# GpSimd's key mask and name scatters, ScalarE's value copy and router exponential: a new order in a fused attention and expert kernel

**Profile.** The page is one execution under the profiler, slowest core; times in us unless marked ns, Lnnn a source line. Parts: engine busy times, 40 slices in busy tenths (PEclk is TensorE's granted clock), DMA queues, the critical chain, the costliest instruction groups (busy, mean ns, idle before and its releaser), DMA issues.

```text
span 519.0 us, 17014 instructions
## 1 busy us (share of the span) xinstructions
PE 468.0 (90%) x4854; PEld 409.4 (79%) x4855; DVE 353.9 (68%) x1108; ACT 313.2 (60%) x1450; POOL 321.4 (62%) x686
## 2 busy tenths in 40 slices
PE   2899999999899999999999997968789999999991
PEld 2788878888788787887887876857689999999991
DVE  2668999999999999999999997553233434343431
ACT  1578889888788888888897887233123232333230
POOL 4366477676776776776776785464645555555631
PEclk9999999999999999999999999999999999999998
DMA  7155465312112112112121146467778888888810
GB/s 226 34 176 207 140 179 175 75 43 68 57 41 66 55 41 81 41 44 77 42 53 52 57 149 198 122 195 239 254 229 258 294 259 277 274 281 263 247 60 1
DMA packets 37905, 73.05 MB, mean 141 GB/s; under 512 B 12762, under 2 KB 21472, under 8 KB 37857
## 3 DMA queue, kind: packets, MB, share of 16 engines
q1 hardware_dynamic: 24752, 32.13, 20.2%
q10 hardware_dynamic: 6048, 23.54, 14.1%
q0 software_dynamic: 7056, 16.79, 10.2%
HBM read 59.06 MB, written 15.07 MB: 143 GB/s over the span
## 4 chain that ended last, share of the span: by engine, by line
PE 59%; ACT 12%; issue 9%; DVE 8%; POOL 5%; another core or an unknown queue 2%; DMA 2%; ACTq 1%; POOLq 1%; DVEq 0%
PE bank L1292 14%; PE bank L1302 14%; PE bank L1402 8%; ACT arena L742 7%; PE bank L1333 6%; PE bank L1341 5%; PE bank L1392 3%; PE bank L1467 3%; DVE negmax L962 2%; PE bank L1279 2%; ACT arena L768 2%; DMA arena<-bd_column 2%; POOL token_names L506 2%; POOL arena L515 1%
## 5 line engine op out<-in xcount | busy, mean ns | idle before, releaser
L742 ACT ACTIVATE arena<-bank,negmax 128x128 f32<-128x128 f32 x512 | 179.5, 403 | 19.0 <-DVE negmax L962 19.0
L742 ACT ACTIVATION_READ_ACCUMULATOR arena<-bank,negmax 128x1 f32 x512 | 124.4, 243 | 0.0
L726 ACT ACTIVATE hid_t<-bank,w_ring 128x128 f32<-128x128 f32 x180 | 51.4, 368 | 120.2 <-PE bank L1292 81.0
L1292 PE MATMUL bank<-g_xt,w_ring 128*128 128x128 f32 x720 | 89.7, 279 | 5.6 <-DVE g_xt L935 4.3
L1302 PE MATMUL bank<-W,hid_t 128*128 x360 | 86.0, 382 | 7.2 <-DVE g_out L951 4.5
L962 DVE TENSOR_REDUCE negmax<-bank 128x4 f32<-128x512 f32 x128 | 84.6, 682 | 11.1 <-PE bank L1325 10.1
L1292 PEld LDWEIGHTS bank<-g_xt,w_ring 128*128 128x128 f32 x720 | 86.0, 195 | 7.2 <-issue 6.8
L1402 PE MATMUL bank<-arena 128*128 128x128 f32 x512 | 73.0, 287 | 9.8 <-DMA arena<-wk 6.3
L951 DVE SCALAR_TENSOR_TENSOR g_out<-bank,g_name,g_out 128x256 f32<-128x256 f32 x45 | 21.8, 484 | 87.7 <-PE bank L1302 78.8
L1333 PE MATMUL bank<-C,arena 128*128 128x128 f32 x512 | 77.1, 273 | 3.1 <-ACT arena L742 1.4
L1302 PEld LDWEIGHTS bank<-W,hid_t 128*128 128x128 f32 x360 | 64.9, 190 | 16.0 <-issue 9.0
(11 more groups left out here) (149 smaller groups left out, 758.5 us busy)
## 6 DMA issues: line engine op xcount, KB each, us to landing
w_ring<-w1b ACTq DMA_DIRECT2D x35, 642.0 KB
token_rows<-rows SPq DMA_DIRECT2D x32, 256.0 KB, 2.2
W<-w SPq DMA_DIRECT2D x14, 512.0 KB, 4.8
w_ring<-w1b SPq DMA_DIRECT2D x10, 642.0 KB
arena<-x SPq DMA_DIRECT2D x32, 128.0 KB, 2.1
arena<-ctxt SPq DMA_DIRECT2D x31, 128.0 KB, 2.1
slot_names<-token_names SPq DMA_DIRECT2D x45, 1.0 KB
g_rows<-token_rows,fetch_idx POOLq DMA_INDIRECT x45
```

Source lines behind the costliest of these rows:

```text
L726: ins = act.activation(hid_t[:, RING[k], ch, :], hid_bank[k][:, ch * P:(ch + 1) * P], ACT.Gelu, bias=w_ring[:, k, B1_AT + ch:B1_AT + ch + 1])
L742: ins = act.activation(probs[:, q, v, :], bank[q][:, v * P:(v + 1) * P], ACT.Exp, bias=negmax[:, b.par, h:h + 1], accum_out=rsum[:, b.par, ...
L1292: ins = pe.matmul(hid_bank[r][:, f * P:(f + 1) * P], w_ring[:, r, at:at + P], g_xt[:, RING[r], ch, :], start=(ch == 0), stop=(ch == DC - 1))
```

**Starting point.**

- median of 3 runs: 519.7 us (518.74 to 519.96)
- the profiled execution's own time: 520.83 us
- its span in the trace: 519.0 us
- mean granted TensorE clock: 0.992
- TensorE matmul busy: 468.0 us (90%)
- VectorE busy: 353.9 us (68%)
- ScalarE busy: 313.2 us (60%)
- GpSimd busy: 321.4 us (62%)
- 60 to 330 us (270 us): TensorE, VectorE busy: 253.2, 243.9 us
- 60 to 330 us (270 us): ScalarE, GpSimd busy: 223.4, 191.0 us

**Computes.**

```python
def flamingo(x, ctx):
    q = layernorm(x) @ wq.T + bq            # split into 16 heads
    k = ctx @ wk.T + bk;  v = ctx @ wv.T + bv
    attn = softmax(q @ k.T / sqrt(16) + causal_mask)
    x = x + tanh(g_xattn) * ((attn @ v) @ wd.T + bd)
    h = layernorm(x)
    logits = h @ router_w
    expert = argmax(logits);  weight = softmax(logits)[expert]
    hid = gelu(h @ w1[expert] + b1[expert])
    return x + tanh(g_ffn) * weight * (hid @ w2[expert] + b2[expert])
```

**Change tried.** Five things change. GpSimd's step takes the given logits right behind the replication, splits the inverse standard deviation into its addition and its power, interleaves the two of a step, and runs `mask_keys` ahead of the residual, the logits and the names; the second name scatter of a pair moves to the end of the following step. ScalarE copies the values (`spread_values`) ahead of rows and keys, and takes the router's exponential one step later, ahead of the attention's exponentials. The bias of queries and keys has a semaphore of its own. The router's weights are folded in bank 7 and no longer in bank 5, and with this some waits of the first steps move. In step 33 the first two row fetches stand ahead of the residual.

```diff
--- before.py
+++ after.py
@@ -259,6 +259,7 @@
 
         gates_loaded = sem("gates_loaded")
         small_loaded = sem("small_loaded")
+        bqk_loaded = sem("bqk_loaded")
         ident_loaded = sem("ident_loaded")
         consts_loaded = sem("consts_loaded")
         q_w_loaded = sem("q_w_loaded")
@@ -495,9 +496,12 @@
                 if not isinstance(value, int):
                     pool.sem_inc(pool_waits, 1)
 
-            def inverse_std(b, var, rs, counter, done_):
+            def guarded(b, var, rs, counter):
 
                 pool.tensor_scalar(rs[:, b.slot, 0:1], var, EPS, None, ALU.add).then_inc(counter, 1)
+
+            def inverse_std(b, rs, counter, done_):
+
                 hold(counter, b.n + 1)
                 pool.tensor_tensor(rs[:, b.slot, 1:2], rs[:, b.slot, 0:1], half[:, :], ALU.pow).then_inc(done_, 1)
 
@@ -559,7 +563,8 @@
             def row_scale(h):
 
                 hold(moments2_ready, h.n + 1)
-                inverse_std(h, moments2[:, h.slot, 1:2], rstd2, rstd2_step, rstd2_ready)
+                guarded(h, moments2[:, h.slot, 1:2], rstd2, rstd2_step)
+                inverse_std(h, rstd2, rstd2_step, rstd2_ready)
 
             def given_logits(c):
 
@@ -571,10 +576,13 @@
                 hold(given_step, c.n + 1)
                 pool.tensor_tensor(given[:, c.slot, :], from_mean[:, 0, :], rw_bias[:, :], ALU.add).then_inc(given_ready, 1)
 
-            def finish_logits(h):
+            def centre(h):
 
                 pool.tensor_scalar(from_mean[:, 1, :], rw_sum[:, :], moments2[:, h.slot, 0:1], None,
                                    ALU.mult).then_inc(centre_ready, 1)
+
+            def finish_logits(h):
+
                 hold(logits_summed, h.n + 1)
                 hold(centre_ready, h.n + 1)
                 pool.tensor_tensor(centred[:, :], summed[:, h.slot, :], from_mean[:, 1, :],
@@ -601,23 +609,35 @@
 
                     hold(mixed_done, t.n - 4)
                     replicate(c)
-                if h.ok():
-                    row_scale(h)
-                if a1.ok():
-
-                    hold(moments_ready, a1.n + 1)
-                    inverse_std(a1, moments[:, a1.slot, 1:2], rstd, rstd_step, rstd_ready)
-                if c.ok():
                     if c.static and c.n == 0:
                         pool.wait_ge(router_ready, 1)
                     given_logits(c)
+                if h.ok():
+                    hold(moments2_ready, h.n + 1)
+                    guarded(h, moments2[:, h.slot, 1:2], rstd2, rstd2_step)
+                if a1.ok():
+                    hold(moments_ready, a1.n + 1)
+                    guarded(a1, moments[:, a1.slot, 1:2], rstd, rstd_step)
+                if h.ok():
+                    centre(h)
+                if a1.ok():
+                    inverse_std(a1, rstd, rstd_step, rstd_ready)
+                if h.ok():
+                    inverse_std(h, rstd2, rstd2_step, rstd2_ready)
                 if t.static and t.n == 1:
                     blank_out()
                 first = a2.static and a2.n == 0
                 if first:
                     pool.wait_ge(ident_loaded, 16)
+                if a2.ok():
                     mask_keys(a2)
+                if first:
                     pool.wait_ge(resid_bias_ready, 1)
+                if t.static and t.n == 33:
+                    for r in range(4):
+                        pool.wait_ge(row_stored[r], 16 * (EARLY_BATCHES // 4))
+                    fetch(0, 0, 0, early_rows)
+                    fetch(1, 1, 0, early_rows)
                 if a2.ok():
 
                     hold(x_loaded[a2.slot], (a2.round + 1) * 16)
@@ -630,15 +650,10 @@
 
                     name_pair(g)
                     scatter_name(g.back(1))
-                if t.static and t.n == 33:
-                    for r in range(4):
-                        pool.wait_ge(row_stored[r], 16 * (EARLY_BATCHES // 4))
-                    fetch(0, 0, 0, early_rows)
-                    fetch(1, 1, 0, early_rows)
-                if a2.ok() and not first:
-                    mask_keys(a2)
-                if g.ok() and g.par == 1:
-                    scatter_name(g)
+                    if t.static and t.n == 30:
+                        scatter_name(g)
+                if g.back(1).ok() and g.par == 0 and not (t.static and t.n == 31):
+                    scatter_name(g.back(1))
                 if t.static and t.n == 4:
                     pool.wait_ge(consts_loaded, 16)
                     write_blanks()
@@ -700,7 +715,7 @@
             act.dma_start(gate_raw[:, :], gates.to_broadcast([P, 2])).then_inc(gates_loaded, 16)
             act.dma_start(c_in[:, 0, :, :].rearrange("p c s -> p (c s)"), ctxt[:, 0, :]).then_inc(c_loaded[0], 16)
             act.dma_start(wk_sb, wk).then_inc(k_w_loaded, 16)
-            act.dma_start(bqk_sb, bqk).then_inc(small_loaded, 16)
+            act.dma_start(bqk_sb, bqk).then_inc(bqk_loaded, 16)
             act.dma_start(bv_sb, bv).then_inc(small_loaded, 16)
             act.dma_start(bd_rep, bd.to_broadcast([P, D])).then_inc(small_loaded, 16)
             act.dma_start(bd_cols, bd_column).then_inc(small_loaded, 16)
@@ -761,7 +776,7 @@
             def biased_keys(a):
 
                 if a.static and a.n == 0:
-                    act.wait_ge(small_loaded, 64)
+                    act.wait_ge(bqk_loaded, 16)
                 act.wait_ge(k_done, a.n + 1)
                 wait(act, k_masked_ready, a.n)
                 for ch in range(DC):
@@ -785,21 +800,22 @@
                 act.activation(exp_logits[:, :, :], shifted[:, :, :], ACT.Exp).then_inc(exp_logits_ready, 2)
 
             def step(t):
-                a, b, c, e = t.back(2), t.back(3), t.back(4), t.back(5)
+                a, b, c, f = t.back(2), t.back(3), t.back(4), t.back(6)
 
                 if c.ok():
                     transposed_probs(c, 3)
+                if b.ok():
+                    spread_values(b)
                 if a.ok():
                     transposed_rows(a)
                     biased_keys(a)
+                if f.ok() and f.par == 1:
+                    exp_of_logits(f)
                 if b.ok():
-                    spread_values(b)
                     for q in range(QUADS):
                         exponentials(b, q)
                 if b.ok():
                     transposed_probs(b, 2)
-                if e.ok() and e.par == 1:
-                    exp_of_logits(e)
 
             run_steps(act, step)
 
@@ -831,6 +847,7 @@
                 dve.tensor_copy(later_bf[:, :, :], const("later").rearrange("p (o k) -> p o k", o=1)
                                 .to_broadcast([P, HQ, RT]))
                 dve.tensor_copy(before_bf[:, :], const("before")).then_inc(consts_cast, 1)
+                dve.wait_ge(small_loaded, 48)
                 dve.wait_ge(tanh_done, 1)
                 dve.tensor_scalar(bd_spread, bd_cols.rearrange("p (c o) -> p c o", o=1).to_broadcast([P, DC, P]),
                                   gate[:, 0:1], None, ALU.mult)
@@ -847,14 +864,14 @@
             def widen_router():
 
                 dve.wait_ge(router_folded, 1)
-                dve.tensor_scalar(wd_sb[:, :, D:WIDE], bank[5][:, 0:2 * E].rearrange("p (c e) -> p c e", c=DC),
+                dve.tensor_scalar(wd_sb[:, :, D:WIDE], bank[7][:, 0:2 * E].rearrange("p (c e) -> p c e", c=DC),
                                   gate[:, 0:1], None, ALU.mult)
-                dve.tensor_copy(rw_sum[:, :], bank[5][:, 32:32 + E]).then_inc(router_wide, 1)
+                dve.tensor_copy(rw_sum[:, :], bank[7][:, 32:32 + E]).then_inc(router_wide, 1)
 
             def keep_router_bias():
 
                 dve.wait_ge(router_bias_done, 1)
-                dve.tensor_copy(rw_bias[:, :], bank[5][:, 48:48 + E]).then_inc(router_ready, 1)
+                dve.tensor_copy(rw_bias[:, :], bank[7][:, 48:48 + E]).then_inc(router_ready, 1)
 
             done = [0]
 
@@ -1128,12 +1145,14 @@
                     early_tiles(2)
                 if b.ok():
                     maxima(b, 3)
+                if b.static and b.n == 0:
+                    keep_router_bias()
                 if t.static and t.n == 30:
                     early_tiles(3)
                 if a2.ok():
 
                     if a2.static and a2.n == 0:
-                        dve.wait_ge(small_loaded, 64)
+                        dve.wait_ge(bqk_loaded, 16)
                     dve.wait_ge(q_done, a2.n + 1)
                     wait(dve, scores_ready, a2.n - 1)
                     for ch in range(DC):
@@ -1145,8 +1164,6 @@
                         fold_gate()
                 if t.static and t.n == 30:
                     early_tiles(4)
-                if b.static and b.n == 0:
-                    keep_router_bias()
                 if t.static and t.n == 30:
                     early_tiles(5)
                 if c.ok():
@@ -1346,22 +1363,22 @@
             def fold_router():
 
                 pe.wait_ge(router_loaded, 16)
```

(14 more changed lines are left out.)

**Forecast.** TensorE was taken to bound the steps from 20 to 325 us, with VectorE almost as full. 519.7 - 2.2 (start) - 7.7 (14 pairs at 0.55 us) = about 510 us, range 503.5 to 516 us.

**Outcome.** Faster: a run takes 3.1% less time than it did.

The changed kernel takes 504.36 us (median of 4 runs, 503.54 to 504.54) and the kernel before 519.83 us (4 runs): a ratio of 0.9691, 95% interval 0.9649 to 0.9732. The profiled execution of after took 503.54 us, with a span of 501.7 us.

The account below looks back on a forecast made before the run.

Parts of the forecast that it names:

- The start: First key bias on ScalarE: a semaphore of its own for bqk ends nearly all of a 2.34 us wait, -2.2 us.
- the steady part: Steps from about 20 to 325 us: 0.55 us gained per router pair, 14 pairs, 7.7 us.
- With the mask ahead, this wait goes: Expert-choosing steps: running GpSimd's key mask before name scatter, logits and residual ends TensorE's 0.63 us wait before the scores.
- 0.91 us for each of some 14 pairs, 12.7 us at most: Steady steps: TensorE's waits of 0.63 us for scores and 0.28 us for values, together the most to be gained.
- 0.55 us: Steady steps: gain taken per pair out of 0.91 us, as VectorE is busy nearly throughout and slows beside GpSimd.
- the 5 us taken off for VectorE: Steady steps: the part of 12.7 us not expected as gain, leaving 7.7 us, because VectorE is nearly full.
- Values first: In the step that does not choose experts, copying values first on ScalarE removes TensorE's 0.28 us wait before the weighted values.
- VectorE and GpSimd: Steady steps: VectorE's fp32 operations stretch beside GpSimd (0.97 us against 0.40); moving the mask frees the router's, burdens row normalisation.
- The way to the slower side: Mask meets normalisation every step, 0.97 us each; VectorE sets the pace, 8 us lost, about 525 us; slower had chance 0.08.

**Why the prediction held in direction and range, and fell short in size.**

It forecast 510 us with a range of 503.5 to 516 us, and 504.36 us were measured, near the lower end. The forecast gain of 9.7 us was 15.5 us in the two medians, 1.6 times as much. The start was forecast rightly; of the steady part one step named the wrong cause and one took off too much. That the forecast came near is in part luck: moved ahead alone, as it reasoned, the mask gave the pairs nothing, and other moves of the same change made its waits go.

**The main cause.** GpSimd's chain of dependent work in the steps that choose experts was too long. In the loop before it took 8.66 us from taking up VectorE's moments, at 179.50 us, to the end of the key mask, at 188.16 us, and TensorE's scores stood waiting at its end. In the steps ahead of the loop, which run the same step unrolled, it took 7.36 us (65.58 to 72.94 us), and there no scores waited. GpSimd's timeline of the kernel before:

```profile
65.58 0.23 POOL L500 TENSOR_SCALAR rstd<-moments 128x1 f32<-128x1 f32 x1 [0.97 <-DVE moments L1088]
...
70.58 1.13 POOL L506 DMA_INDIRECT token_names<-name,pos  x1 [0.35 <-POOL name L592]
71.74 1.20 POOL L515 TENSOR_TENSOR arena<-arena,C 128x256 f32<-128x256 f32 x2
...
179.50 0.23 POOL L500 TENSOR_SCALAR rstd<-moments 128x1 f32<-128x1 f32 x1 [1.27 <-DVE moments L1088]
...
185.83 1.10 POOL L506 DMA_INDIRECT token_names<-name,pos  x1 [1.02 <-issue]
```

The gaps between its operations are wider in the loop, 1.02 us for 0.35 ahead of the scatter; whether it is the one more instruction behind each of GpSimd's waits there (`sem_inc` in `hold`) was not tested. The change takes the given logits out of this chain (a term of the router's logits that is made from the moments of an older batch and needs nothing of the new ones), and runs the two additions and then the two powers, with the mean's product between, instead of one addition and its power after the other. With these few moves, and the mask and both scatters left where they were, the chain is 6.98 us long, a pair of steps takes 18.13 us and the kernel 503.9 us, as with the whole change (18.13 us, 504.4 us). Without them, with ScalarE's new order and GpSimd's old one, the chain takes 8.63 us, a pair 19.27 us and the kernel 516.8 us; of the difference between these two kernels 1.6 us lie in the first step of their traces (12.27 and 10.63 us), where TensorE's granted clock differed. With the second scatter moved instead, a pair takes 19.22 us and the kernel 514.6 us. By the traces the given logits are 1.0 us of the 1.65 us by which the chain is shorter; which of the moves is worth how much of the kernel's time was not measured.

**The start: right.** It said that ScalarE waits at the first key bias for the last of four small loads and that its own semaphore saves 2.2 us. The bias starts 2.45 us and the first scores 2.4 us earlier. With that part alone the kernel took 0.9943 (0.9893 to 0.9993) of the time before.

**"With the mask ahead, this wait goes": the wait went, but the mask's place was not why.** With the mask put back behind logits, names and scatter, and all else as changed, the kernel took 503.9 us. With the mask alone moved ahead it took 513.7 us: TensorE no longer waited for the mask, but 0.82 to 1.46 us in each choosing step of the loop for GpSimd's replicated reciprocals. The step read who was waited for, and took the last piece of the chain for its cause.

**"0.91 us for each of some 14 pairs, 12.7 us at most", of which 0.55 us was taken: the waits were counted in the wrong steps and came to about the right sum, and the deduction was mis-sized.** TensorE's waits for scores and for values in the trace of before, from 16 to 315 us (total in us, times, longest):

```profile
PE bank L1320 <- issue: 6.5, 9, 1.2
PE bank L1341 <- ACT arena L777: 5.9, 22, 0.4
```

Together they are 12.4 us, and neither is left after the change. But the wait for the mask lies in nine steps and not in 14, none of them among the eight ahead of the loop; that for the values lies in 22 steps, and not in every second one alone. That the sum agrees with 12.7 us is luck. A pair of the loop lost 1.12 us (19.25 to 18.13), and the steady part from batch 1 to 31 gave 12.9 us, as much as was named as the most: the term that was too small is the 0.55 us that was taken of 0.91, and the 5 us taken off for VectorE did not come. The 16 steps from batch 9 to 25 gave 8.6 us; the unrolled steps ahead and behind gave 1.9 and 2.4 us.

**Values first: right, but it shows only where GpSimd is in time.** It said that TensorE waits 0.28 us for values that ScalarE spreads last. With ScalarE's old order and GpSimd's new one this wait of 0.28 us is back, with early steps of 9.15 us instead of 8.92. With ScalarE's new order and GpSimd's old one the pairs are as long as before: a gain on one engine stays hidden while another's chain ends later.

**VectorE and GpSimd: the mechanism was right, its balance was not foreseen.** It said that VectorE's float32 operations stretch beside GpSimd, that the router's would be freed and the normalisation burdened, and took 0.36 of 0.91 us a pair off for it. The groups of VectorE's lines between 100 and 250 us, busy time and mean in ns, before:

```profile
L976 DVE TENSOR_SCALAR arena<-arena,moments,rstd 128x256 f32<-128x256 f32 x16 | 7.9, 493 | 0.0
L976 DVE TENSOR_SCALAR rows<-rows,moments,rstd 128x256 f32<-128x256 f32 x16 | 7.8, 489 | 0.0
L1066 DVE TENSOR_TENSOR shifted<-logits,route_max 128x28 f32<-128x28 f32 x8 | 6.3, 786 | 0.0
L1068 DVE TENSOR_TENSOR route_order<-route_eq,C 128x28 f32<-128x28 f32 x8 | 3.7, 467 | 0.0
L1065 DVE TENSOR_TENSOR route_eq<-logits,route_max 128x28 f32<-128x28 f32 x8 | 2.9, 357 | 0.3
```

and after:

```profile
L993 DVE TENSOR_SCALAR arena<-arena,moments,rstd 128x256 f32<-128x256 f32 x17 | 11.2, 656 | 0.0
L993 DVE TENSOR_SCALAR rows<-rows,moments,rstd 128x256 f32<-128x256 f32 x17 | 6.9, 405 | 0.0
L1085 DVE TENSOR_TENSOR route_order<-route_eq,C 128x28 f32<-128x28 f32 x9 | 2.4, 265 | 0.0
L1083 DVE TENSOR_TENSOR shifted<-logits,route_max 128x28 f32<-128x28 f32 x9 | 1.7, 192 | 0.0
L1082 DVE TENSOR_TENSOR route_eq<-logits,route_max 128x28 f32<-128x28 f32 x9 | 1.7, 188 | 0.3
```

The three routing lines fall from 1.61 to 0.65 us in each pair, and the two normalisations rise from 0.98 to 1.06 us in each step: in a pair 0.97 us of VectorE's time are won and 0.16 us paid, where the forecast had counted a loss. That VectorE's time counts is shown: two more GpSimd operations beside the routing, whose result nothing reads, made a pair 18.90 us long and TensorE wait 0.41 us for exponentials that waited for VectorE's maxima. How the loss before divides between the late mask and the collisions stays open, since one late chain brought both. The Trainium skill, "SBUF — State Buffer", section "Who interferes with whom", says that a VectorE instruction with two inputs in SBUF contends with a GpSimd instruction that reads SBUF, and that `tensor_reduce` on trn2 never does. By that rule the subtract is held and the maxima are not; the trace agrees: 786 against 192 ns for the subtract, 121 and 123 ns for the router's maximum, which reads the logits in SBUF, and 682 ns in both kernels for the maxima of the scores, which are read from PSUM.

**The first step: not foreseen.** The forecast has no term for the router's folding in another bank. Before, TensorE waits 1.1 us in the first step for VectorE's copy of the router's bias, which frees that bank; with the semaphore alone changed the step still takes 10.21 us, and 9.31 after. With the bank moved, ScalarE's new order and of GpSimd's only the mask ahead it takes 9.30 us, so GpSimd's other moves are not needed for it. No run moved the bank alone.

**The way to the slower side did not come.** It had the mask meet the normalisation in every step at 0.97 us. That line took 0.66 us in the mean, the other normalisation became shorter, and what the routing won was six times what both together cost.

**What to carry to other kernels.**

When a wait ends with the last piece of an engine's in-order chain, measure the chain from what released it to what it releases, and look first for work in it that does not depend on its start and for gaps between dependent pairs; moving the last piece ahead alone handed the wait to the next one here. Count a wait in the steps where the trace shows it, since unrolled steps and looped steps of one code can differ, here by 1.3 us in one chain. A gain on one engine may show only once another engine's chain is short enough, so two reorderings are to be measured apart and together.

**What the runs showed of the hardware.**

GpSimd's addition and power on 128x1 take 0.23 and 0.57 us, with 0.18 us between them in the loop when the power waits for its own addition; two additions and then two powers leave no such gap (0.49 us and 1.08 us for two).

In five kernels the first step with scores took 10.5 to 12.3 us, and in three others 9.3 us. Two of them, that with added GpSimd operations and the changed kernel itself, have the same code there, and took 12.17 and 9.31 us. Their stretch from 20 to 28 us, in this order (columns: length, busy time of TensorE, its weight loads, VectorE, ScalarE and GpSimd with their counts, then the granted clock, the share of DMA and GB/s):

```profile
20.00:28.00 8.00, 8.00 (x52) 7.37 (x53) 3.43 (x11) 4.60 (x25) 2.45 (x8) 0.57 0.36 117
```

```profile
20.00:28.00 8.00, 7.96 (x107) 6.60 (x107) 4.97 (x15) 7.05 (x36) 3.59 (x10) 1.00 0.49 166
```

The granted clock was 0.57 in the one, most of the stretch at the lower level of 1.2 GHz, and 1.00 in the other, the full 2.4 GHz. Ahead of it both had a clock of 1.00 and TensorE busy for 4.00 us from 12 to 16 us and 3.52 us from 16 to 20 us. It cost 2.9 us. In five of the ten traces this stretch was below 1.00 (two at 0.57, three at 0.79, where the step took some 10.6 us), and nothing in the traces tells why; the comparisons by early steps and pairs lie behind it.
